# Mean and variance of seven batches' rows: one GpSimd pass over 28 columns instead of 28 VectorE aggregates

**Trace summary.** One profiled execution on the slowest core, in us unless ns is written; L12 is line 12 of the kernel. 1 busy time (PEld: TensorE's weight loads), 2 busy tenths in 40 slices (PEclk: granted clock), 3 DMA queues, 4 the chain that ended last, 5 costly groups with the idle time before them and its releaser, 6 DMA issues.

```text
span 544.2 us, 9902 instructions
## 1 busy us (share of the span) xinstructions
PE 486.5 (89%) x3083; PEld 182.6 (34%) x3083; DVE 422.8 (78%) x999; ACT 341.0 (63%) x666; POOL 335.4 (62%) x779
## 2 busy tenths in 40 slices
PE   6699999999999998999999999989999657999920
PEld 5132223223322322232233223222222445777720
DVE  6999999988998997899989989988970531245454
ACT  2038877988788786878887887868788201222100
POOL 5858345745475767777886886678176774255440
PEclk9569999999999998999999999999999969899975
DMA  7435554565455457443533334273210002244258
GB/s 210 77 72 85 99 109 110 103 139 125 98 98 111 91 100 137 110 71 59 108 65 58 68 66 79 40 101 52 48 24 4 5 5 78 76 124 138 66 189 307
DMA packets 127916, 50.40 MB, mean 93 GB/s; under 512 B 105850, under 2 KB 120012, under 8 KB 127864
## 3 DMA queue, kind: packets, MB, share of 16 engines
q1 hardware_dynamic: 123064, 44.82, 39.6%
q0 software_dynamic: 3072, 2.52, 1.8%
q10 hardware_dynamic: 1728, 2.43, 1.2%
HBM read 13.64 MB, written 14.78 MB: 52 GB/s over the span
## 4 chain that ended last, share of the span: by engine, by line
PE 64%; DVE 14%; DMA 6%; POOL 5%; issue 5%; ACT 3%; SPq 2%; POOLq 0%; ACTq 0%; DVEq 0%
PE ps L512 18%; PE ps L480 13%; DVE neg_max L965 10%; PE ps L498 8%; PE ps L626 5%; PE ps L554 5%; PE ps L612 5%; PE ps L544 3%; ACT probs L680 3%; DMA qm<-qa 2%; POOL dispatched_rows L1290 2%; PE ps L549 2%; PE ps L564 1%; DMA probs<-expert_rows 1%; DMA x_all<-in_L_attn_x_dram 1%
## 5 line engine op out<-in xcount | busy, mean ns | idle before, releaser
L965 DVE TENSOR_REDUCE neg_max<-ps 128x1 f32<-128x512 f32 x512 | 323.5, 683 | 27.1 <-PE ps L498 25.0
L680 ACT ACTIVATE probs<-ps 128x512 f32<-128x512 f32 x512 | 275.5, 604 | 58.0 <-PE ps L480 57.6
L512 PE MATMUL ps<-probs,va 128*25 128x512 f32 x1024 | 135.6, 602 | 0.4 <-ACT probs L680 0.4
L498 PE MATMUL ps<-ks,qs 64*128 64x512 bf16 x512 | 126.0, 392 | 8.6 <-DMA qs<-qa 5.0
L480 PE MATMUL ps<-qm,ks 64*128 64x512 bf16 x512 | 113.2, 388 | 6.0 <-DMA qm<-qa 3.2
L480 PEld LDWEIGHTS ps<-qm,ks 64*128 64x128 bf16 x512 | 28.8, 93 | 168.6 <-ACT probs L680 129.6
L1290 POOL DMA_INDIRECT dispatched_rows<-rec,slot x55 | 55.0, 1000 | 17.2 <-issue 15.3
L1335 POOL DMA_INDIRECT expert_rows<-q,meta x32 | 31.1, 973 | 36.1 <-DVE q L1035 30.3
L1174 POOL TENSOR_SCALAR qa<-neg_max 128x16 bf16<-128x16 f32 x32 | 8.4, 261 | 71.5 <-DVE neg_max L965 71.5
L498 PEld LDWEIGHTS ps<-ks,qs 64*128 64x128 bf16 x512 | 34.4, 96 | 36.5 <-DVE neg_max L965 25.1
L554 PE MATMUL ps<-yT,rw_s 128*128 128x512 f32 x64 | 36.1, 655 | 1.2 <-ACT yT L714 0.8
(11 more groups left out here) (160 smaller groups left out, 565.4 us busy)
## 6 DMA issues: line engine op xcount, KB each, us to landing
expert_rows<-blank SPq DMA_DIRECT2D x16, 256.0 KB, 2.9
w<-in_L_ffn_ew_dram SPq DMA_DIRECT2D x16, 256.0 KB, 3.2
probs<-expert_rows SPq DMA_DIRECT2D x16, 256.0 KB, 4.8
dispatched_rows<-blank SPq DMA_DIRECT2D x4, 520.0 KB, 3.2
rec_l<-dispatched_rows SPq DMA_DIRECT2D x8, 260.0 KB, 4.0
x_all<-in_L_attn_x_dram SPq DMA_DIRECT2D x8, 256.0 KB, 4.7
out_dram<-probs ACTq DMA_DIRECT2D x8, 256.0 KB, 5.3
dispatched_rows<-rec,slot POOLq DMA_INDIRECT x64, 2.2
```

Source lines behind the costliest of these rows:

```text
L498: pe.matmul(side_bank("plain", X, 2 * u + i), qs[X % 2][head, pair, tt * P:(tt + 1) * P], ks[X % 4][head, pair, :], start=True, stop=True) ...
L512: mm = pe.matmul(acc[32 * h:32 * h + VSTEP, :], va[b % 3][:, st, at:at + VSTEP], probs[:, st, h, :], start=(n == 0 and st == 0), stop=(n = ...
L680: act.activation(probs[:, st, 2 * pair + i, :], act_bank("exp", G, 2 * j + i), ACT.Exp, scale=SCALE).then_inc(act_read, 1)
L965: v.tensor_reduce(neg_max[X % 2][:, pair, tt, i, :], side_bank("plain", X, 2 * u + i), AXIS.X, ALU.max, negate=True).then_inc(dve_read, 1)
```

**Old kernel.**

| what | value |
|---|---|
| time, median of 3 runs (lowest to highest) | 544.35 us (544.2 to 544.65) |
| the profiled execution: its own time, its span | 546.02 us, 544.2 us |
| PE busy | 486.5 us, 89% |
| DVE busy | 422.8 us, 78% |
| ACT busy | 341.0 us, 63% |
| POOL busy | 335.4 us, 62% |
| POOL idle before `qa<-neg_max` (L1174, 32 times), ended mostly by DVE | 71.5 us |
| PE's granted clock, 22 to 28 us and 40 to 100 us of the span | 0.50 and 1.00 |

**Task.**

```python
def _layernorm(x, axis=-1, eps=1e-05):
    m = jnp.mean(x, axis=axis, keepdims=True)
    v = jnp.var(x, axis=axis, keepdims=True)
    return (x - m) / jnp.sqrt(v + eps)
...
x = x + _L0_attn_ref(_layernorm(x, axis=-1), ...)   # 16 heads of 8 columns, 512 x 512 scores, softmax
x = x + _L0_ffn_ref(_layernorm(x, axis=-1), ...)    # top 2 of 8 experts, 512 places each
```

**Modification.**

`bn_aggr` of batches 1 to 7 (seven calls of `gather`, four instructions each) goes out of VectorE's program. GpSimd, ahead of its first `normalise_in`, waits for all statistics and computes from them, for all seven batches at once, half the difference of the two means, its square, the sum of the two squares over C plus eps, and the negated mean: eight instructions over 7 x 4 columns. `normalise_in` keeps its `pow` and its four writes of z and loses the two small operations that `scales` did for each batch.

```diff
--- before.py
+++ after.py
@@ -311,7 +311,7 @@
         qT_in = [sem(f"qT_in{i}") for i in range(2)]
         mT_in = [sem(f"mT_in{i}") for i in range(2)]
         split_k_done, split_done, m_done = sem("split_k_done"), sem("split_done"), sem("m_done")
-        stat_a_done, z_done = sem("stat_a_done"), sem("z_done")
+        stat_a_done, agg_q, z_done = sem("stat_a_done"), sem("agg_q"), sem("z_done")
         xbo_done, stat_b_done, y_norm = sem("xbo_done"), sem("stat_b_done"), sem("y_norm")
         gap_done, egap_done, mask_done, route_done = (sem("gap_done"), sem("egap_done"), sem("mask_done"),
                                                       sem("route_done"))
@@ -789,7 +789,6 @@
             v.wait_ge(x_rest_in, 16 * (NB - 1))
             for b in range(1, NB):
                 statistics(x_all[:, b, :, :], stat_a[:, b, :, :], range(TT), st_q)
-            gather(stat_a[:, 1, :, :], mv_a[:, 1, :, :], st_q, 1, stat_a_done)
             v.wait_ge(pe_c, 3)
             v.wait_ge(small_in, 16 * 2)
             v.tensor_tensor(bo_row[:, :], raw[:, 0:C], bo_raw[:, :], ALU.add).then_inc(dve_c, 1)
@@ -969,8 +968,6 @@
 
                 b, g = G // GB, G % GB
                 k, i = b - 1, b - 2
-                if G == -1 and live(j - 2, NB - 2):
-                    gather(stat_a[:, j, :, :], mv_a[:, j, :, :], st_q, j, stat_a_done)
                 for name, reader, n, part in small_uses(G, j):
                     if reader != "dve":
                         continue
@@ -1183,9 +1180,31 @@
                 pool.tensor_tensor(ln(1), ln(0), halves, ALU.pow).then_inc(sem_q, 1)
                 pool.wait_ge(sem_q, 3 * i + 3)
 
+            def aggregates():
+
+
+                even, odd = stat_a[:, 1:NB, :, 0:3], stat_a[:, 1:NB, :, 3:6]
+                var, mean, apart_by, squared = ln_a[:, 0, 1:NB, :], ln_a[:, 2, 1:NB, :], mv_a[:, 1:NB, :, 0], mv_a[:, 1:NB, :, 1]
+                pool.wait_ge(st_q, TT * NB)
+                pool.tensor_tensor(apart_by, even[:, :, :, 1], odd[:, :, :, 1], ALU.subtract).then_inc(agg_q, 1)
+                pool.tensor_tensor(var, even[:, :, :, 2], odd[:, :, :, 2], ALU.add).then_inc(agg_q, 1)
+                pool.tensor_tensor(mean, even[:, :, :, 1], odd[:, :, :, 1], ALU.add).then_inc(agg_q, 1)
+                pool.wait_ge(agg_q, 1)
+                pool.tensor_scalar(apart_by, apart_by, 0.5, 0.0, ALU.mult, ALU.add).then_inc(agg_q, 1)
+                pool.wait_ge(agg_q, 2)
+                pool.tensor_scalar(var, var, 1.0 / C, EPS, ALU.mult, ALU.add).then_inc(agg_q, 1)
+                pool.wait_ge(agg_q, 4)
+                pool.tensor_tensor(squared, apart_by, apart_by, ALU.mult).then_inc(agg_q, 1)
+                pool.tensor_scalar(mean, mean, -0.5, 0.0, ALU.mult, ALU.add).then_inc(agg_q, 1)
+                pool.wait_ge(agg_q, 6)
+                pool.tensor_tensor(var, var, squared, ALU.add).then_inc(agg_q, 1)
+                pool.wait_ge(agg_q, 8)
+
             def normalise_in(b):
-                pool.wait_ge(stat_a_done, b + 1)
-                scales(lambda n: mv_a[:, b, :, n], lambda n: ln_a[:, n, b, :], neg_half[:, b, :], ln_q, b - 1)
+                if b == 1:
+                    aggregates()
+                pool.tensor_tensor(ln_a[:, 1, b, :], ln_a[:, 0, b, :], neg_half[:, b, :], ALU.pow).then_inc(ln_q, 1)
+                pool.wait_ge(ln_q, b)
                 need(pool, split_k_done, GB * (b - 1))
                 need(pool, light_full, light_turn("zT", b - 2))
                 for tt in range(TT):
```

**Predicted.** The prediction took VectorE's row maxima to set the prologue's pace, with the aggregates on that chain; 544.35 us less 1.2 us gave about 543.15 us, range 542.2 to 544.3 us.

**Effect.** Change in run time: -0.36%.

| what | before | after |
|---|---|---|
| time, median of 22 runs each (lowest to highest) | 544.46 us (543.12 to 547.88) | 542.35 us (540.83 to 544.61) |
| ratio after to before, 95% interval | | 0.9964 (0.9952 to 0.9975), so 1.96 us less (1.4 to 2.6) |
| the profiled execution: its own time, its span | 546.02 us, 544.2 us | 541.28 us, 539.5 us |

The two profiled executions lie 4.7 us apart and so overstate the difference; single executions of one kernel differ by 3.8 us after the change and 4.8 us before.

The account below looks back on a forecast made before the run.

Parts of the forecast that it names:

- VectorE's aggregates lie on the path, 0.29 us a batch, four batches ahead of the first projection: Prologue, 18 to 40 us: removing four batches' aggregates ahead of TensorE's projection at 33.40 us saves about 1.15 us.
- The sixth batch is free, the seventh may add 0.3 us: Behind the first projection: VectorE idles 0.36 us at the sixth batch; removing the seventh's aggregates may gain 0.3 us.
- GpSimd's eight steps cost 2.3 to 2.7 us and vanish in its wait of 1.77 us: GpSimd before the maxima at 28.53 us: about 1.9 us later net of dropped operations, nearly all absorbed by waiting.
- Half a us a batch on GpSimd is worth nothing: Later batches: GpSimd gains half a us each, but in waits that it has anyway.
- TensorE and ScalarE set the pace later and keep what was won: Behind the prologue: TensorE and ScalarE set the pace, so the time won there stays won.
- The clock may rise at the old moment and take 0.94 us back: Second projection, 36.79 us: at half clock 2.07 us in place of 1.13, leaving about 544.1 us; strongest way to no gain.
- The sum, 1.2 us: Whole kernel: 544.35 us less 1.2 us gives about 543.15 us.
- The prologue's term: Ahead of the first projection: four batches of aggregates at 0.29 us leave the chain, about 1.15 us.

**Why the forecast was right, and why the gain was larger.**

**The main cause.** The kernel became 1.96 us faster (544.46 to 542.35 us median, ratio 0.9964, interval 0.9952 to 0.9975) because the 28 aggregates left VectorE's program. The traces show two ways in which that acts. First, the aggregates stood between the row maxima that set the pace of the prologue. Without them the first projection starts 1.0 us earlier and the first value sums 1.26 us earlier (39.42 in place of 40.68 us), and that lead stays. Second, with 28 instructions fewer a fetch of code on DMA queue q14 falls one group later. Before, it stood in the DMA transpose that carries the shifted queries of the last batch's first group. That transfer took 5.33 us from issue to landing with the fetch and 4.68 us without it, and the step to that group, from one copy of the row maxima on GpSimd to the next, fell by 0.65 us. The two add up to 1.91 us. That this meets the 1.96 us so closely is partly luck: the 1.26 us come from one pair of executions, and the clock has a part in them.

**Shown.** Putting the aggregates back on VectorE, with GpSimd's new steps kept, took all of the gain (544.86 us, ratio 1.0004). Leaving the aggregates out and nothing in their place gave all of it (542.58 us, ratio 0.9957). So the gain hangs on VectorE's part alone. The second way was shown on the trace by moving the code alone. The kernel before with 18 setup instructions merged away, aggregates in place, lost the fetch and the pause and took 9.89 us for that step in place of 10.47. The change with 28 small memsets ahead of the prologue got both back, 10.66 us, and with 543.64 us against 543.89 of before it kept no gain that can be told from nothing (0.9991, 0.9974 to 1.0008). With the same memsets behind the attention the gain was whole (541.94 against 543.96 us, 0.9954). The pause of about 0.6 us in this transfer comes and goes with the fetch in ten of ten traces, and the single packets tie it to the fetch: 20 to 23 packets of the transfer were stuck for 0.4 to 1.0 us behind it in each of the five traces that have it there.

**Argued.** That the fetch is of VectorE's code is inferred: it moves with the number of VectorE's instructions. Queue q14 does not carry VectorE's code alone, for another of its fetches came at 29.6 to 30.0 us in the five kernels with GpSimd's old program and at 23.1 to 23.4 us in the five with its new one, whatever VectorE did.

**What stays open.** Each way alone gave a time whose interval holds no change. With the aggregates moved to later slots, which leaves the shorter prologue alone, the kernel took 544.2 against 543.89 us: at most 1.0 us of gain by its interval, though its trace has the prologue shorter by 1.32 us. With the memsets ahead it was 0.25 us, and with the code moved alone 0.6 us. Their sum is below 1.96 us, within the intervals. In the kernel with memsets ahead 0.86 us was lost at another group, where the transfer of the shifted queries was issued late. Three things might make up the rest:

- With the fetch in place TensorE's clock fell behind that wait in two of five traces, at 1.15 and 1.25 us, and never without it; but five against five do not settle that, and the granted clock of whole executions is no higher after the change (0.948 in the mean of 22) than before (0.949 in 68).
- In the prologue the clock rose at 33.1 to 34.4 us in five of six kernels with no aggregates or few in it and at 37.0 us in the sixth, against 35.9 to 38.0 us in the four with all of them; from the first row maximum to the first value sums these took 20.6 to 21.1, 21.7, and 22.0 to 22.8 us. So the clock seems to add to the gain there, which no run separates.
- Behind the last group the trace of the change was 0.9 us shorter than both of before. Three of the five traces without the fetch took 142.5 to 142.9 us there, the other two 143.6 and 144.4 us (the latter with the memsets in that stretch), and the five with it 143.5 to 144.3 us; no run isolates it.

**Point by point.**

- *VectorE's aggregates lie on the path, 0.29 us a batch, four batches ahead of the first projection.* Right. From the first row maximum to the first projection the four kernels with the aggregates there took 14.67 or 14.68 us, the six without 13.92 to 13.94: 0.75 us for three batches. With the batch ahead of the first maximum the projection came 1.0 us earlier (33.40 to 32.40 us); the forecast had said 1.15. That fourth batch does not count in every execution: in two kernels that kept it VectorE stood idle behind it for 0.25 and 0.27 us until TensorE delivered.
- *The sixth batch is free, the seventh may add 0.3 us.* The sixth is free: from the first projection to the second it took 3.39 us with the aggregates and 3.39 us with none in their place, where the clock rose about as late. The seventh added nothing: from a second projection at full clock to the value sums it took 3.88 or 3.89 us with it and without.
- *GpSimd's eight steps cost 2.3 to 2.7 us and vanish in its wait of 1.77 us.* Right in kind; they took 1.87 us, since a 128x28 operation costs 0.21 to 0.27 us, hardly more than one of 128x4 (0.20 us). They delay its work by 1.3 us, and 0.22 us of the wait is left; in two other kernels with these steps nothing of it was left, and the first copy of the row maxima came no more than 0.03 us later for it.
- *Half a us a batch on GpSimd is worth nothing.* Right: with two small operations put back in each batch the lead was 1.38 us at group 2 and 1.39 us at group 13. (The time of that kernel, 541.03 us, says little, since all its DMA transposes ran faster.)
- *TensorE and ScalarE set the pace later and keep what was won.* Right: the lead was 1.27 us at 72 us and 1.24 us at 179 us.
- *The clock may rise at the old moment and take 0.94 us back.* It can: with the aggregates left out and nothing put in, the clock rose at about 37.0 us, the second projection took 1.63 us in place of 1.13, and the value sums led by 0.38 us only. In the change's trace the clock rose at about 34.3 us, and it gave 0.26 us instead of taking any. The forecast had the clock as a loss alone. TensorE: Matmul & The Clock Gate in the Trainium skill, section "What's actually happening", has it that "the default state is throttled, and activity releases the throttle". The fall agrees: in the trace of before TensorE had been idle since 12.4 us when the clock fell at about 16.2 us. The rise these rows do not explain by it alone: from 20 to 26 us the profile of before has TensorE busy for 6.00 of 6.00 us at a granted clock of 0.50, and in every trace the clock rose only once the first projection had begun.
- *The sum, 1.2 us.* The prologue's term was sized well, 1.15 us against 1.0 at the projection and 1.26 at the value sums. What the forecast lacks is a term: it counted only what VectorE no longer does, and not that every later instruction moves in its code. That term is 0.65 us on the trace. With it the time fell 0.8 us below the forecast, to within 0.15 us of the low end of the range. In Runtime: NRT & Kernel Launch of the Trainium skill, section "Instruction fetch mechanics", each engine streams its code by DMA in blocks while it runs, and the cost of crossing from one block to the next is called "mostly hidden". Of the 27 fetches on q14 here the one in that transfer was not hidden; for the others no run shows a cost.

The clock rows of the prologue, 34 to 40 us (granted clock third from the end): before, after, and with the aggregates left out:

```profile
34.00:40.00 6.00, 5.73 (x24) 2.26 (x22) 5.64 (x21) 3.81 (x10) 2.32 (x14) 0.78 0.01 2
```

```profile
34.00:40.00 6.00, 5.86 (x32) 1.84 (x30) 5.35 (x10) 4.95 (x12) 3.28 (x17) 0.98 0.24 44
```

```profile
34.00:40.00 6.00, 5.72 (x24) 2.07 (x22) 4.62 (x9) 4.18 (x10) 2.51 (x16) 0.75 0.10 19
```

After the change the clock was up nearly from the start of this stretch; in the other two it rose in the middle.

**What to carry to other kernels.**

Price a small operation by what it stands between: 0.29 us between two steps that set the pace counts in full, while 1.3 us more ahead of a wait of 1.77 us costs nothing. Adding or removing instructions on an engine can also move where the rest of its code is fetched, here by about one group for 18 to 28 instructions; when a trace shows a gain or loss far from the edit, look for the instruction queues in the DMA view there, and move the code without the work (a few idle-time memsets, or merged ones) before a story is told. Two profiled executions can differ by more than the kernels do, 4.7 against 2.0 us here: take the size from many runs and the place from steps that several traces repeat.

**What the runs showed of the hardware.**

- A single code packet of about 8 KB on queue q14, early in a DMA transpose, goes with a pause of the transpose of about 0.6 us that begins half a us behind it (8 to 42 GB/s where 129 to 221 GB/s ran before). In the pause some 20 packets of 256 bytes are stuck and end together. The 16 KB packet on q8 that every trace has in that flight goes with a longer one near the flight's end (13 GB/s or less for about 1.3 us in the kernel before with the shorter setup). Not every fetch inside a transpose leaves such a knot of packets, but 112 of 114 knots had a fetch start within the 2 us ahead of them, and the other two while they stood.
- Memsets of two columns on VectorE cost next to nothing in a row: 14 of them start within 0.2 us.
- The transposes ran at 279 to 297 GB/s in place of some 200 to 220, and took 2.7 in place of 3.1 us (keys, median), in the one kernel where a new tile of 32 bytes stood ahead of the others; a new tile of 256 bytes at the same place changed nothing. That the address is the cause was not tried. Share of the 16 engines' span, after and then that kernel:

```profile
q1 hardware_dynamic: 123064, 44.82, 40.8%
```

```profile
q1 hardware_dynamic: 123064, 44.82, 36.5%
```
